# Experts: the low parts of the weights on VectorE in the first chunk, instead of on GpSimd in the third

**Profile.** One profiled execution on the slowest core, in us unless ns is written; L12 is line 12 of the kernel. 1 busy time (PEld: TensorE's weight loads), 2 busy tenths in 40 slices (PEclk: granted clock), 3 DMA queues, 4 the chain that ended last, 5 costly groups with the idle time before them and its releaser, 6 DMA issues. The chain is left out here.

```text
span 2033.7 us, 31425 instructions
## 1 busy us (share of the span) xinstructions
PE 1776.5 (87%) x9938; PEld 1013.1 (50%) x9938; DVE 1311.7 (65%) x2187; ACT 1169.2 (57%) x2095; POOL 402.1 (20%) x398
## 2 busy tenths in 40 slices
PE   5699879998699999999898887999999868988887
PEld 3233346776365555565476743333333225635675
DVE  2788744766356655664467768888888535524776
ACT  3377866776255555555554443777777754254443
POOL 2000014332033322333133430000000000002333
PEclk8699988999599999999799986999999978897998
DMA  2511012110100000000021104000000000000321
GB/s 111 157 36 33 17 32 74 66 58 21 45 5 5 5 2 5 5 2 2 25 100 64 70 14 141 20 19 17 19 19 17 6 0 1 1 0 24 108 77 42
DMA packets 43414, 74.42 MB, mean 37 GB/s; under 512 B 9052, under 2 KB 25108, under 8 KB 39700
## 3 DMA queue, kind: packets, MB, share of 16 engines
q1 hardware_dynamic: 43308, 73.06, 10.9%
HBM read 58.13 MB, written 13.85 MB: 35 GB/s over the span
## 5 line engine op out<-in xcount | busy, mean ns | idle before, releaser
L627 DVE TENSOR_REDUCE neg_max<-scores 128x2 f32<-128x1024 f32 x384 | 459.8, 1223 | 83.3 <-PE scores L688 81.7
L602 ACT ACTIVATE probs<-scoresT 128x512 f32<-128x512 f32 x768 | 416.5, 595 | 166.5 <-PE scoresT L700 159.2
L1133 PE MATMUL up_ps<-h_parts,w_up_parts 128*128 128x512 f32 x1200 | 318.1, 418 | 40.4 <-POOL w_down_parts L1331 31.8
L1133 PEld LDWEIGHTS up_ps<-h_parts,w_up_parts 128*128 128x128 f32 x1200 | 240.4, 202 | 104.7 <-issue 40.2
L1269 DVE TENSOR_TENSOR hidden_parts<-hidden,hidden_parts 128x512 fp32r<-128x512 f32 x232 | 191.1, 844 | 79.7 <-ACT hidden_parts L1190 75.0
L700 PE MATMUL scoresT<-q_stack,k_stack 64*128 64x512 f32 x768 | 194.8, 504 | 39.3 <-ACT probs L602 38.4
L1141 PE MATMUL down_ps<-hidden_parts,w_down_parts 128*128 128x512 f32 x792 | 208.2, 406 | 4.4 <-DVE hidden_parts L1269 4.2
L711 PE MATMUL values<-probs,v_group 128*32 128x512 f32 x1536 | 206.4, 609 | 0.4 <-ACT probs L602 0.4
L700 PEld LDWEIGHTS scoresT<-q_stack,k_stack 64*128 64x128 f32 x768 | 73.0, 187 | 254.9 <-ACT probs L602 236.7
L688 PE MATMUL scores<-k_stack,q_stack 62*128 62x512 f32 x768 | 167.5, 454 | 36.1 <-DVE neg_max L627 14.4
L1671 DVE CUSTOM_DVE_ANT_0 biased<-scores,alibi 128x128 bf16<-128x128 f32 (+3 forms) x256 | 114.7, 485 | 117.0 <-PE scores L1776 116.9
(11 more groups left out here) (256 smaller groups left out, 2507.6 us busy)
## 6 DMA issues: line engine op xcount, KB each, us to landing
weights_of<-scratch_comb SPq DMA_DIRECT2D x25, 1024.0 KB, 4.7
q_stack<-scratch_q SPq DMA_DIRECT2D x32, 96.0 KB
k_stack<-scratch_k SPq DMA_DIRECT2D x32, 96.0 KB
scratch_q<-hi SPq DMA_DIRECT2D x12, 256.0 KB, 2.7
scratch_k<-hi SPq DMA_DIRECT2D x12, 256.0 KB, 3.2
q_stack<-max_parts SPq DMA_DIRECT2D x192, 4.0 KB
q_stack<-scratch_q SPq DMA_DIRECT2D x64, 48.0 KB
k_stack<-scratch_k SPq DMA_DIRECT2D x64, 48.0 KB
```

Source lines behind the costliest of these rows:

```text
L602: nc.scalar.activation(probs[:, kt, j], st_ps[:, (TILES * gp + t) % ST_BANKS], ACT.Exp, scale=scale).then_inc(s["exp"].sem, 1)
L627: nc.vector.tensor_reduce(neg_max[:, gp % 2].rearrange("p (h c) -> p h c", h=2)[:, :, u], sc_ps[:, ring_slot(p, name)], X, ALU.max, negate ...
L1133: mm = nc.tensor.matmul(up_ps[:, n % 4], wup[:, q, w_part, k, t * P:(t + 1) * P], hp[:, h_part, cols(c)], start=w_part + h_part == 0, stop ...
```

**Old kernel.**

- device time, median of 3: 2035.81 us
- device time of the profiled execution: 2035.45 us
- its span: 2033.7 us
- busy: PE / DVE / ACT / POOL: 87% / 65% / 57% / 20%
- PE idle before the up matmuls (L1133), all three layers: 40.4 us, 31.8 of it ended by the second subtraction on POOL (L1331), 18 times
- POOL subtractions of the up weights (L1329): 25, 34.4 us busy, median 1284 ns

**Computes.**

```python
def _mlp(x, w1, w2, w3):
    h = jax.nn.silu(x @ w1.T) * (x @ w3.T)
    return h @ w2.T
...
y = jnp.zeros_like(xt)
for e in range(E):
    y = y + _mlp(xt, w1[e], w2[e], w3[e]) * combine[:, e:e + 1]
z = _mlp(xt, sw1, sw2, sw3)
return (y + z).reshape(shape)
```

**Modification.** The four operations that make the parts of an expert's weights now run on VectorE, one after another, each subtraction behind a wait for its own copy. They stand in VectorE's chunk 0, between the activations of chunk 1 and the weighting of chunk 0. GpSimd keeps only its sums and, in expert 0, the low parts of the activations.

```diff
@@ VectorE, split_weights @@
                 dve.wait_ge(s["down"].sem, s["down"].at(B * (e - 1)))
                 nc.vector.tensor_copy(wup[:, q, 0], wu[:, q]).then_inc(s["w_hi"].sem, 1)
                 nc.vector.tensor_copy(wdp[:, q, 0], wd[:, q]).then_inc(s["w_hi"].sem, 1)
+                dve.wait_ge(s["w_hi"].sem, s["w_hi"].at(2 * e + 1))
+                nc.vector.tensor_tensor(wup[:, q, 1], wu[:, q], f32(wup[:, q, 0]), ALU.subtract
+                                        ).then_inc(s["w_lo"].sem, 1)
+                dve.wait_ge(s["w_hi"].sem, s["w_hi"].at(2 * e + 2))
+                nc.vector.tensor_tensor(wdp[:, q, 1], wd[:, q], f32(wdp[:, q, 0]), ALU.subtract
+                                        ).then_inc(s["w_split"].sem, 1)
@@ VectorE, step @@
                 for c in range(B):
                     if after := following(e, q, i, c):
                         hidden(after)
-                    if c == 1 and (after := following(e, q, i, B - 1)):
+                    if c == 0 and (after := following(e, q, i, B - 1)):
                         split_weights(*after[:3])
@@ GpSimd @@
-            def split_weights(e, q, i):
-                pool.wait_ge(s["w_hi"].sem, s["w_hi"].at(2 * (e + 1)))
-                nc.gpsimd.tensor_tensor(wup[:, q, 1], wu[:, q], f32(wup[:, q, 0]), ALU.subtract
-                                        ).then_inc(s["w_lo"].sem, 1)
-                nc.gpsimd.tensor_tensor(wdp[:, q, 1], wd[:, q], f32(wdp[:, q, 0]), ALU.subtract
-                                        ).then_inc(s["w_split"].sem, 1)
-
-            split_weights(0, 0, 0)
             for c in range(B):
-                if c == 2:
-                    split_weights(1, 1, 0)
...
                 for c in range(B):
-                    if c == 2 and (after := following(e, q, i, B - 1)):
-                        split_weights(*after[:3])
```

**Estimate beforehand.** TensorE was taken to bound the expert chunks, its gaps being waits for GpSimd's second subtraction. Waits 33, clock 10 and remainders 1 us gave 44, less 4 for VectorE: 40 us less, 1996 us, range 1988 to 2010 us.

**Effect.** The kernel now needs 2.6% less time.

The kernel takes 1984.24 us after the change (median of 4 runs, 1982.94 to 1985.9), against 2036.7 us before (4 runs). The ratio is 0.9744, with a 95% interval of 0.9727 to 0.9761: faster by 2.6%, some 52 us. The spans of the two profiled executions, 2033.7 and 1981.6 us, differ by 52.1 us.

What follows compares the result with a forecast made beforehand.

Steps and rivals of the forecast that it cites:

- The waits: At expert seams, TensorE's waits for GpSimd's second subtraction vanish: about 5 in layer 0, 7 in layer 1, 6 in layer 3; 33 us.
- The clock: Groups behind waits, slowed 1.7 us as the clock falls during the wait: five in layer 3, one in layer 1; 10 us.
- The remainders: The first up group behind a wait is otherwise 0.1 us longer than an undisturbed one; 1 us saved in all.
- VectorE as the new limit: In 13 gated experts the parts delay VectorE's chunk 2 product past TensorE's lead by perhaps 0.3 us; 4 us lost.
- GpSimd's interference: VectorE loses GpSimd's interference, which lengthened a pair of activation subtractions from 1.47 to 2.84 us.
- The starts: The starts of the layers change by less than 1 us each.
- The rival that the change would make TensorE wait in chunk 0 instead: VectorE's extra 1.6 us makes TensorE wait 2 us and the clock fall: 48 us given back, 2044 us; slower given 0.04.

**Why the direction was right and the gain larger than predicted.**

The main cause of the 52 us is that TensorE no longer waits for the next expert's low parts. It had waited for GpSimd's second subtraction 18 times, 31.8 us in all: 1.38 us in each of five seams between experts in layer 0, and 1.95 us in seven in layer 1 (once 1.53) and six in layer 3. After the change no weight part ends a wait of TensorE. What made the parts late was a 1.3 us sum of GpSimd that stood ahead of them: with only these two operations put before that sum, still on GpSimd, the kernel took 1983.83 us, with both engines' parts one chunk earlier 1983.73 us, with everything on VectorE in the chunk where its copies had stood 1985.15 us, and with the change itself 1984.24 us, against 2036 to 2039 us before. With everything on VectorE but one chunk later than the copies had stood, TensorE waited for the parts at 19 seams, 49.8 us in all, and the kernel took 2066.74 us. So it is the time at which the parts are ready that counts, not the engine.

The prediction of 40 us less failed in three terms of its sum: it put the clock at 10 us (14 measured) and the restarts at 1 us (4.5 measured), and it took off 4 us for a new wait for VectorE that did not come (one wait of 0.24 us in its place). Point by point, with the sum that the two traces give:

- **The waits, predicted 33 us.** Measured 31.8 us, all gone. This term held.
- **The clock, predicted 10 us.** This term was too small. I counted six slow groups behind a wait, five in layer 3 and one in layer 1, and there were nine: I had seen the second half of layer 1's seams only, and the first half has three more (4.44, 4.35 and 4.25 us for a group that takes 2.91). Each is worth 1.6 us, the difference of an expert of layer 3 with the granted clock at 0.92 (20.4 us) and at 1.00 (18.8 us). The prediction had the clock fall during the wait. It fell just behind it: over a wait (1940.3 to 1942.2 us) the granted clock was still 1.00, the level of 2.4 GHz, and from 1943.2 to 1945.2 us, with TensorE busy again, it was 0.50, that of 1.2 GHz. Over the 4.4 us of a slow group it was 0.61 in the mean, and 1.00 over the 12.5 us behind it (the lines stand below). Nine times 1.6 is 14.4 us.
- **The remainders, predicted 1 us.** Also too small. An expert with a wait and the clock up took 18.8 us, one without a wait takes 16.6: of these 2.2 us the wait is 1.95, and 0.25 us more comes with the stop. The prediction counted only the part that shows in the group, 0.1 us (3.01 us against 2.91). The other 0.15 us is the overlap of two groups' records in an undisturbed stream, which a stop takes away: after the change the down group of 1876.98 us ends at 1878.54 (1.56 us), and the next up group has started at 1878.39. In 18 seams 0.25 us is 4.5 us.
- **VectorE as the new limit, predicted 4 us lost.** This step failed in kind. The block on VectorE was sized well (1.6 us predicted, 1.48 measured), but TensorE has more lead on VectorE's product than I gave it: its groups come every 4.15 us through the block as elsewhere. The product is ready 0.3 us ahead of the group that needs it, and 0.1 us ahead of its weight load, where 0.3 us late was predicted. VectorE does two products back to back that it otherwise does 1.36 us apart, and is on the beat again two chunks on. The one new wait is 0.24 us in the first stretch of layer 1.
- **GpSimd's interference, of no worth.** That VectorE loses it was right: its activation subtractions take 717 ns in the mean, 844 before. That pays for the added operations too (1302.6 us busy against 1311.7). But it is worth no time: with both engines early the pair still took 2.87 us and the kernel 1983.73 us.
- **The starts, predicted under 1 us each.** This held. In layer 0 the first up matmul comes 1.6 us earlier, but the router's operations on VectorE end later, and the layer gains 0.6 us beyond its seams. The start of layer 1 loses 0.3 us.

The clock lines of the kernel before: a slow group and the stretch behind it, and then two seams with the same wait, of which only the first brought a slow group.

```profile
core 0: us, PE busy (x) PEld busy (x) DVE busy (x) ACT busy (x) POOL busy (x), PEclk, DMA share, GB/s
1921.90:1926.30 4.40, 4.40 (x12) 3.51 (x13) 1.66 (x3) 1.01 (x2) 1.27 (x1) 0.61 0.31 89
1926.30:1938.80 12.50, 12.50 (x56) 10.18 (x55) 10.15 (x17) 7.08 (x13) 2.94 (x3) 1.00 0.24 84
```

```profile
1050.61 4.44 PE L1133 MATMUL up_ps<-h_parts,w_up_parts 128*128 128x512 f32 x12 [1.95 <-POOL w_down_parts L1331]
...
1903.09 3.01 PE L1133 MATMUL up_ps<-h_parts,w_up_parts 128*128 128x512 f32 x12 [1.96 <-POOL w_down_parts L1331]
```

The sum: 31.8 + 4.5 + 14.4 = 50.7 us in the seams, 0.6 us at the start of layer 0, 1.2 us between the expert layers that I can't attribute, less 0.3 us at the start of layer 1: 52.2 us of the 52.1 us between the spans, where 40 were predicted. Of the 12 us missed, 4 are the penalty that never came, 4 the clock, 3.5 the restarts. The range, 1988 to 2010 us, was cut too close below: its lower end left 8 us for all three, and all three erred to the same side.

The rival that the change would make TensorE wait in chunk 0 instead, so that the clock fell there (2044 us), did not come about. Its sum counted the 4 us of VectorE's penalty a second time and should have read 2040 us. That a wait for VectorE costs as much as one for GpSimd is shown, though, by the kernel that makes all parts on VectorE one chunk later than the copies had stood, at 2066.74 us: an expert of layer 1 with a wait of 2.61 us and a fall of the clock took 21.0 us in it (1089.25 to 1110.29 us), 4.4 us more than the 16.6.

Of the clock the Trainium skill says in "TensorE: Matmul & The Clock Gate", Part 1, "the default state is throttled, and activity releases the throttle". The traces agree at the seams: where a group ran slow, TensorE had been idle for 1.94 us or more, and no group behind a wait of 1.37 to 1.53 us ran slow. The length of the wait alone does not decide it, though: near the start of layer 0, behind 1.26 us of idle time, a group took 4.60 us before the change and 5.49 us after it. The page "SBUF — State Buffer", section "Who interferes with whom", states that a VectorE instruction with two inputs in SBUF contends with a GpSimd instruction that reads SBUF, and that one with at most one SBUF input, outside the 2-port performance modes, does not. That too agrees: GpSimd's subtraction of 256 columns took 1.17 us beside the activation subtractions and 0.75 us beside the products that read PSUM, and a pair of activation subtractions took 1.47 us alone and 2.84 us beside GpSimd's two subtractions.

**What to carry to other kernels.**

When the bottleneck engine waits for a part that a slow engine makes, look first at what stands ahead of that part in the slow engine's order, and at when the consumer asks for it: here a reordering of one line was worth as much as moving the work to the faster engine. Price such a wait as the idle time, plus the restart, plus what the clock takes: here 1.95 us of idle time cost 2.2 us where the clock held and 3.8 us where it fell. Count the falls over every seam of the trace, not over a sample of them. Before charging a busy engine for an inserted block, compare the end of its product with the time at which the consumer starts to need it.

**What the runs showed of the hardware that had not been expected.**

- A wait of the same length does not always bring the clock down: of the twelve waits of 1.94 to 1.96 us in the kernel before, nine were followed by a slow group; of the nineteen of 2.25 to 2.71 us in the kernel that makes all parts on VectorE one chunk later than the copies had stood, sixteen; of the six of 1.37 to 1.53 us in the kernel before, none. It differs between runs, too: all six kernels have a wait of 2.05 us early in layer 1, and the group behind it ran slow (4.39 to 4.55 us) in three of the six traces and not in the others (3.03 to 3.06 us). A count of falls in one trace is therefore a sample.
- Three kernels other than the change have the parts ready in time: all parts on VectorE one chunk later than in the change, both engines' parts one chunk earlier than before, and GpSimd's two subtractions ahead of its sum. They lie within 1.5 us of each other and of the change, 1983.7 to 1985.2 us, although GpSimd's busy time in them differs by up to 66 us (341.0, 394.6 and 407.1 us). An engine at 20% of the span has room for that without a trace in the time.
